# First cross attention: maxima from the high parts' 64 rows, as pairs of products in the two halves of the array's rows

### What does this kernel compute?

```python
q = jnp.einsum('bsc,hcd->bhsd', xn, wq)          # 16 heads of 32, 56 queries
k = jnp.einsum('btc,hcd->bhtd', yn, wk)          # 1500 keys, 64 channels of context
v = jnp.einsum('btc,hcd->bhtd', yn, wv)
a = jax.nn.softmax(jnp.einsum('bhsd,bhtd->bhst', q, k) * D ** (-0.5), axis=-1)
o = jnp.einsum('bhst,bhtd->bhsd', a, v)
```

### What does the change do?

In the first cross attention alone, a maximum is taken from the product of the high parts of queries and keys, over 64 rows, where before the product was over 128 rows and had the low part of the queries in it. (The maximum is only subtracted inside the softmax, so its low part does not enter the result.) The products come in pairs: the one of the pair takes its weights and its data from rows 0 to 63 (`Q`), the other from rows 64 to 127 (`QM`), each into a bank of its own; one semaphore increment follows the second. The pairs stand at every second score tile (`MAX_AT` of (2, 0, 2, 0) for (1, 1, 1, 1)), with two products ahead of the loop for three. The ring keeps its three banks. `Q` now has the high part in rows 0 to 63 and the low part in rows 64 to 127. In the part ahead of the loop the maxima no longer wait for the low parts, and on VectorE the four block reductions and the subtractions that make the low parts stand in another order. The second cross attention keeps its products (`MAX_SIDE` 1).

```diff
--- before.py
+++ after.py
@@ -653,7 +653,7 @@
         if n >= 2:
             pe.wait_ge(self.first_max, n - 1)
         for k in range(NKC):
-            rows, keys = self.layer.max_operands(0, b, k)
+            rows, keys = self.layer.max_operands(0, b, k, 0)
             last = nc.tensor.matmul(K.ps[0:BR, self.FIRST_BANKS[n % 2] + k, 0:KC], rows, keys, start=True, stop=True)
         last.then_inc(self.first_mm, 1)
@@ -662,19 +662,24 @@
         done = self.layer.MAX_FIRST + UNIT_MAX * w + sum(sum(n) for n in self.layer.MAX_AT[:k]) + sum(self.layer.MAX_AT[k][:i])
         return range(done, min(done + self.layer.MAX_AT[k][i], UNIT_MAX * (UNITS - 1)))
-    def pe_max(self, pe, n):
-        nc, K = self.K.nc, self.K
-        w, i = 1 + n // UNIT_MAX, n % UNIT_MAX
-        b, k = divmod(i, NKC)
-        if i == 0:
-            for r in self.layer.max_ready(w, b):
-                pe.wait_ge(*r)
-        if n >= len(self.MAX_BANKS):
-            pe.wait_ge(self.mx_read, n - len(self.MAX_BANKS) + 1)
-        rows, keys = self.layer.max_operands(w, b, k)
-        nc.tensor.matmul(K.ps[0:BR, self.MAX_BANKS[n % len(self.MAX_BANKS)], 0:KC], rows, keys, start=True, stop=True
-                         ).then_inc(self.mx_mm, 1)
+    def pe_max(self, pe, some):
+        nc, K, side = self.K.nc, self.K, self.layer.MAX_SIDE
+        for n0 in some[::side]:
+            last_n = n0 + side - 1
+            if n0 % UNIT_MAX == 0:
+                for r in self.layer.max_ready(1 + n0 // UNIT_MAX, 0):
+                    pe.wait_ge(*r)
+            if last_n >= len(self.MAX_BANKS):
+                pe.wait_ge(self.mx_read, last_n - len(self.MAX_BANKS) + 1)
+            for n in range(n0, n0 + side):
+                b, k = divmod(n % UNIT_MAX, NKC)
+                rows, keys = self.layer.max_operands(1 + n // UNIT_MAX, b, k, n % side)
+                last = nc.tensor.matmul(K.ps[0:BR, self.MAX_BANKS[n % len(self.MAX_BANKS)], 0:KC], rows, keys, start=True,
+                                        stop=True)
+            last.then_inc(self.mx_mm, side)
     def pe_max_rows(self, pe, w):
         nc, K = self.K.nc, self.K
@@ -729,16 +734,14 @@
         for st in range(STEPS):
             w, k = divmod(st, UNIT_STEPS)
             if st == 0:
-                for n in range(self.layer.MAX_FIRST):
-                    self.pe_max(pe, n)
+                self.pe_max(pe, range(self.layer.MAX_FIRST))
             for i in range(STEP_T):
                 self.pe_scores(pe, st, i)
                 at_end = (k, i) == (UNIT_STEPS - 1, STEP_T - 1) and w + 1 < UNITS
                 if at_end:
                     self.pe_max_rows(pe, w + 1)
                 else:
-                    for n in self.maxima(w, k, i):
-                        self.pe_max(pe, n)
+                    self.pe_max(pe, self.maxima(w, k, i))
                 for _ in range(self.jobs_at.count((st, i, 0))):
                     self.bg.pe(pe, 1)
@@ -878,7 +880,8 @@
-    MAX_FIRST, MAX_AT = 3, ((1, 1, 1, 1), (1, 1, 1, 1), (1, 1, 1, 1))
+    MAX_SIDE, MAX_FIRST, MAX_AT = 2, 2, ((2, 0, 2, 0), (2, 0, 2, 0), (2, 0, 2, 0))
     Q_BANKS, VB_BANK, O_BANKS, M_BANKS = (6, 7), 5, (0, 1), (5, 3, 2, 5)
     def __init__(self, K, WQT, WKM, w_loaded, xT, x_ready, wv, wv_last, wv_loaded, lny_g, lny_g_last, lny_b, oT, m_done, filled,
@@ -968,10 +971,11 @@
             nc.scalar.copy(self.by_head(K.Q, every, c, u), self.q_psum(every, c, u)).then_inc(self.qh_done, 1)
     def dve_queries(self, dve, c):
-        nc, K, low = self.K.nc, self.K, slice(0, 64)
+        nc, K, low = self.K.nc, self.K, slice(64, 128)
         dve.wait_ge(self.qh_done, NB * (c + 1))
         for u in range(NB):
+            dve.wait_ge(self.qm_done, NB * c + u + 1)
             q = self.by_head(K.Q, low, c, u)
             nc.vector.tensor_tensor(q, self.q_psum(low, c, u), q.bitcast(F32), ALU.subtract).then_inc(self.ql_done, 1)
@@ -991,20 +995,22 @@
     def max_ready(self, w, b):
-        return [(self.ql_done, NB * (b // 2) + 1 if w == 0 else NB * HEADS // 4)] + [self.high_ready] * self.unit(w)[0]
+        if w == 0:
+            return [(self.qh_done, NB * (b // 2) + 1)]
+        return [(self.qm_done, NB * HEADS // 4)] + [self.high_ready] * self.unit(w)[0]
     def scores_ready(self, w):
         if w == 0:
-            return [(self.qm_done, 2 * NB)] + self.filled
-        return [(self.qm_done, NB * HEADS // 4)] + [self.low_ready] * self.unit(w)[0]
+            return [(self.qm_done, 2 * NB), (self.ql_done, 2 * NB)] + self.filled
+        return [(self.qm_done, NB * HEADS // 4), (self.ql_done, NB * HEADS // 4)] + [self.low_ready] * self.unit(w)[0]
     def unit(self, w):
         return divmod(w, HEADS // UH)
-    def max_operands(self, w, b, k):
+    def max_operands(self, w, b, k, half):
         u, _ = self.unit(w)
-        c = UC * w + BR * b
-        return self.K.Q[:, c:c + BR], self.K.YH[:, KEYS * u + KC * k:KEYS * u + KC * k + KC]
+        c, rows, keys = UC * w + BR * b, slice(64 * half, 64 * half + 64), slice(KEYS * u + KC * k, KEYS * u + KC * k + KC)
+        return (self.K.QM if half else self.K.Q)[rows, c:c + BR], self.K.YH[rows, keys]
     def max_rows(self, w):
         return self.K.QM[0:NBLK, UC * w:UC * w + UC]
@@ -1094,7 +1100,7 @@
     UNITS_BY_ACT = range(UNITS - 1)
     FIRST_BLOCKS = (0, 2, 1, 3)
-    MAX_FIRST, MAX_AT = 3, ((1, 1, 1, 1), (1, 1, 1, 1), (1, 1, 1, 1))
+    MAX_SIDE, MAX_FIRST, MAX_AT = 1, 3, ((1, 1, 1, 1), (1, 1, 1, 1), (1, 1, 1, 1))
     G_HEADS = 4
     GC = G_HEADS * SQ
     Q_BANK = 6
@@ -1639,10 +1645,8 @@
             pe.wait_ge(bg.low_done, bg.lows[n_first])
             xa0.pe_first_max(pe, 0)
             xa0.pe_first_max(pe, 1)
-            pe.wait_ge(xl0.ql_done, 2 * NB)
+            xl0.pe_queries(pe, 2)
             xa0.pe_first_max(pe, 2)
-            xl0.pe_queries(pe, 2)
             xl0.pe_queries(pe, 3)
             xa0.pe_first_max(pe, 3)
@@ -1783,10 +1787,12 @@
             ln2.dve(dve, o, lambda: bg.dve_scale(dve, 1))
             ln_x2.dve(dve, o, lambda: bg.dve_scale(dve, 2))
             bg.dve(dve, NKC)
+            xa0.dve_first_max(dve, 0)
             xl0.dve_queries(dve, 0)
+            xa0.dve_first_max(dve, 1)
             xl0.dve_queries(dve, 1)
-            for b in range(NBLK):
-                xa0.dve_first_max(dve, b)
+            xa0.dve_first_max(dve, 2)
+            xa0.dve_first_max(dve, 3)
             xl0.dve_queries(dve, 2)
             xl0.dve_queries(dve, 3)
             xa0_out.dve_base(o)
```

### What does the profiler show before the change?

How to read it: one execution, slowest core, us unless ns; L and a number is a source line. 1 busy time by engine, 2 the same in 40 slices (tenths; PEclk the granted TensorE clock), 3 DMA queues, 4 the chain that set the end, 5 groups by cost and what they waited for, 6 DMA issues and landing times.

```text
span 203.7 us, 4368 instructions; the slowest of 8 cores (203.1 to 203.7 us)
## 1 busy us (share of the span) xinstructions
PE 192.6 (95%) x1749; PEld 148.9 (73%) x1749; DVE 111.9 (55%) x246; ACT 115.0 (56%) x282; POOL 54.5 (27%) x58
## 2 busy tenths in 40 slices
PE   8789999699999999999999999999999998989995
PEld 8766667567565665645389899899777786769994
DVE  5267778897674766601042272349798985023421
ACT  2238697266585476565343566522678777862662
POOL 5605646520099991000010400133000000103000
PEclk9999999999999999999999999999999999999999
DMA  7999950000000799967980000299300000000000
GB/s 114 275 234 286 363 161 0 2 0 3 0 0 5 151 189 219 210 140 216 325 283 4 5 0 0 72 225 373 159 3 0 3 3 2 3 3 0 0 3 11
DMA packets 3603, 20.60 MB, mean 101 GB/s; under 512 B 545, under 2 KB 1045, under 8 KB 2431
## 3 DMA queue, kind: packets, MB, share of 16 engines
q1 hardware_dynamic: 3583, 20.32, 37.4%
HBM read 15.65 MB, written 0.06 MB: 77 GB/s over the span
## 4 chain that ended last, share of the span: by engine, by line
PE 74%; DVE 8%; DMA 8%; ACT 5%; issue 2%; SPq 2%; POOL 1%
PE ps L1022 10%; DMA arena<-in_ctx 8%; PE ps L676 7%; PE ps L1308 7%; PE ps L1299 7%; PE ps L117 6%; PE ps L1015 6%; PE ps L1016 5%; PE ps L1222 5%; PE ps L1208 4%; PE ps L522 3%; DVE xa_MP L815 2%; PE ps L657 2%; PE ps L529 2%; PE ps L242 2%
## 5 line engine op out<-in xcount | busy, mean ns | idle before, releaser
L782 ACT ACTIVATE arena<-ps 125x448 f32<-125x448 f32 x96 | 47.8, 543 | 21.2 <-PE ps L1016 13.1
L815 DVE TENSOR_REDUCE xa_MP<-ps 112x1 f32<-112x500 f32 x72 | 44.8, 674 | 13.7 <-PE ps L676 13.2
L117 PE MATMUL ps<-minus_half 128*128 128x128 f32 x184 | 25.6, 287 | 1.1 <-POOL euler L1564 0.9
L117 PEld LDWEIGHTS ps<-minus_half 128*128 128x128 f32 x184 | 23.8, 201 | 2.5 <-issue 1.1
L1335 ACT ACTIVATE arena<-ps,consts 128x112 f32<-128x112 f32 x64 | 17.2, 358 | 12.2 <-PE ps L1308 12.2
L185 POOL TENSOR_TENSOR ln_rstd<-ln_var,minus_half 112x1 f32<-112x1 f32 x9 | 5.1, 568 | 61.2 <-DVE ln_var L169 61.2
L1022 PE MATMUL ps<-arena,ytw 125*64 125x448 f32 x96 | 20.6, 551 | 0.0
L1208 PE MATMUL ps<-Q,KS 128*125 128x224 f32 x96 | 18.3, 284 | 1.2 <-ACT Q L767 0.8
L1208 PEld LDWEIGHTS ps<-Q,KS 128*125 128x125 f32 x96 | 15.6, 186 | 5.2 <-issue 1.8
L1015 PE MATMUL ps<-Q,YH 128*125 128x448 f32 x48 | 18.8, 392 | 0.0
L1016 PE MATMUL ps<-QM,YLM 128*125 128x448 f32 x48 | 17.5, 365 | 0.0
(11 more groups left out here) (175 smaller groups left out, 294.5 us busy)
## 6 DMA issues: line engine op xcount, KB each, us to landing
W<-in_w SPq DMA_DIRECT2D x4, 2048.0 KB
KS<-W SPq DMA_DIRECT2D x12, 375.0 KB, 6.7
V<-in_fold SPq DMA_DIRECT2D x1, 1280.0 KB, 17.3
arena<-in_a SPq DMA_DIRECT2D x2, 512.0 KB, 12.3
arena<-in_a SPq DMA_DIRECT2D x1, 1024.0 KB, 6.1
arena<-in_a SPq DMA_DIRECT2D x3, 256.0 KB, 8.2
arena<-in_ctxT SPq DMA_DIRECT2D x1, 750.0 KB, 11.6
arena<-in_ctx SPq DMA_DIRECT2D x1, 672.0 KB
```

Source lines behind the costliest of these rows:

```text
L117: self.nc.tensor.matmul(self.ps[:, bank, 0:128], some, some, start=True, stop=True, skip_group_check=True)
L782: nc.scalar.activation(K.PT[:, st % 2, i, :], K.ps[0:TT, self.SCORE_BANKS[n % len(self.SCORE_BANKS)], 0:UC], ACT.Exp, scale=self.scale).th ...
L815: nc.vector.tensor_reduce(K.xa_MP[0:BR, i:i + 1], K.ps[0:BR, self.MAX_BANKS[n % len(self.MAX_BANKS)], 0:KC], axis=AX.X, op=ALU.max).then_i ...
```

### What were the times without the change?

| | |
|---|---|
| time, median of 3 runs | 206.09 us (205.32 to 206.29) |
| the profiled execution's own time | 205.54 us |
| its span, slowest core | 203.7 us (cores: 203.1 to 203.7) |
| TensorE busy | 192.6 us (95%), 1749 products |
| VectorE busy | 111.9 us (55%) |
| ScalarE busy | 115.0 us (56%) |
| GpSimd busy | 54.5 us (27%) |
| chain that ended last | TensorE 74%, VectorE 8%, DMA 8%, ScalarE 5% |
| granted TensorE clock | 1.00 on all cores |

### What was predicted before the run?

The prediction took TensorE to set the pace in the loop of the first cross attention. Its terms, -2.7 + 1.4 + 0.9 = -0.4 us, led to a forecast of 205.7 us, range 203.8 to 208.3.

### Faster or slower?

Change in run time: +5.4%.

The changed kernel took 216.82 us (median of 6 runs, 216.36 to 218.15) against 205.85 us for the kernel before beside it. The ratio is 1.0539, 95% interval 1.0498 to 1.0581: slower by 11 us. The forecast was 205.7 us, nothing clear of noise. The ratio leaves out one execution of the kernel before that took 231.65 us, in a slower state into which any kernel on all 8 cores falls now and then.

A forecast was written before the change was run, and what follows sets the result against it.

The forecast's parts named there:

- each pair saves 0.15 us: First cross attention's loop: two maximum products running at once save 0.15 us a pair, 2.7 us over 18 pairs.
- waits of 1.4 us for the ring of three banks, 0.9 in the first unit and 0.55 in the others: In the loop, a pair needs the previous pair's first reduction; waits of 0.9 and 0.55 us, 1.4 in all.
- the loop starts 0.9 us later: Ahead of the loop, low parts between VectorE's reductions end the work at about 45.4 us instead of 44.6.
- The rival, 208.4 us for products that do not overlap: In the loop, products on different rows do not overlap, saving vanishes, waits stay: 208.4 us; slower by over 0.5% got 0.28.

### Why was the prediction wrong?

**The main cause is the clock of TensorE, which the prediction had no term for.** It took all durations from a trace in which the granted clock is 1.00 throughout, and summed them as if it stayed so. In the changed kernel it fell to 0.50 from about 40 to 57 us on the slowest core. The part ahead of the loop became 4.6 us longer and the first unit of the loop 4.6 us longer, 9.2 of the 11.3 us of span. How much of that is the clock: the first unit took 19.74 us, the first 8 of them at half clock, and 16.23 us (44.66 to 60.89) on a core that ran the same loop at 1.00 throughout, so 3.5 us there. Ahead of the loop about 3.3 us, an estimate: the 4.75 us by which the way from the first query products to the transpose of the maxima grew (34.28 to 49.25 us, against 34.41 to 44.63), less the 1.45 us that the new order costs at full clock. Together some 7 of 11 us. Filling TensorE's idle time before the third query chunk with unread products held the clock at 1.000 on seven of eight cores and brought the kernel from 216.8 to 211.8 us. The kernel before already has such unread products at other waits (`keep_clock`, 184 products); the change made a new wait where there are none.

**Two things of the change bear on the fall, and each was seen to let the clock fall without the other's increase.** The stronger is the products over 64 rows. With nothing but the rows of the twelve first maxima changed in the kernel before, same waits and the same busy time (1.70 and 0.77 us in two windows of 2 us), the clock fell on seven of eight cores and the kernel took 210.05 us instead of 205.5. The other is idle time. With these products over all rows, 0.4 us more of waiting and the pairs in the loop, two of eight cores still lost the clock ahead of the loop, where no maximum was from 64 rows; five lost it among the first 64-row pairs, and the kernel took 211.63 us where its undisturbed cores stood 2.3 to 3.2 us above the kernel before. The changed kernel has both: first maxima from 64 rows, and 1.96 us of idle time in one piece where the kernel before had 0.30 and 1.24 us. That the length of the one idle piece decides was refuted: with 1.29 us as the longest and 64-row products the clock fell on six of eight cores. How the two add up, and why cores with the same program differ, is not shown. The Trainium skill (TensorE: Matmul & The Clock Gate, Part 1) says that the clock is set by how busy the engine has been recently; the runs agree as to idle time. They differ as to rows: equal busy time in the profile with half the rows gave another clock, and there the measurement decides.

**The step "each pair saves 0.15 us" had the wrong sign.** Right was that products on different halves of the rows run at once: both of a pair start at 58.98 us. The Trainium skill (TensorE: Matmul & The Clock Gate, Part 3: Packing small matmuls) says the same of different row groups, and here the trace agrees. Missed was the cost of the change of shape. Between full-row products the next weights are loaded behind the running product; at the change to 64 rows and back the load starts only with its own product. So a pair costs 0.60 us against 0.44 for two full products, and a single 64-row product between full ones costs 0.60 as well, against 0.22. The kernel before shows the same behind its value products, 0.30 us between two starts where 0.20 is usual, so the cost could have been read ahead. With single ones the second unit of the loop took 17.51 us at full clock, with pairs 14.52, in the kernel before 13.58. Three units with pairs cost 1.1, 0.9 and 1.1 us more (the first by the core that kept its clock), 3.1 us, where 2.7 us were to be saved.

**The step "waits of 1.4 us for the ring of three banks, 0.9 in the first unit and 0.55 in the others" was too small for the placement, and does not add to the pairs.** With full-row products in the change's places, at full clock, the three units took 1.9, 0.7 and 0.95 us more than before, 3.5 in all, no less than the 3.1 with 64-row pairs. So the places alone would cost what the loop lost, and the change of shape alone 2.9 (18 pairs at 0.16 us, an estimate); the two lie over each other, since the longer pairs fill time in which TensorE would have waited. Which would be left if the other were mended is not shown.

**The step "the loop starts 0.9 us later" was right in sign, and too small.** With the clock held at 1.00 by unread products the way from the first query products to the transpose grew from 10.2 to 12.55 us, of which 0.88 us is VectorE's wait for the added products: about 1.45 us. In that run the last of the four reductions waited 0.39 us for its products; the sum had the reductions back to back.

**The rival, 208.4 us for products that do not overlap,** named a wrong mechanism, and even at full clock the kernel would stand above it and above the range of 203.8 to 208.3: 205.85 us and the 1.45 and 3.1 us give 210.4, an estimate. With the old order ahead of the loop the two cores that kept their clock had spans of 206.9 and 207.4 us against 203.7.

### What carries over to other kernels?

Before a product is cut to part of the array's rows, look at its neighbours: a half-row product between full-row ones exposes two weight loads, here 0.38 us more than a full product, and a second one beside it only brings that back to 0.16 us for the pair. Where an engine's time comes from a trace at full clock, ask at each new wait and each lighter product whether the clock will hold, and read the granted clock of every core first when a small change costs per cents. Letting TensorE make its products ahead of a wait instead of behind it gained next to nothing (214.57 us with, 215.10 without): the idle time is the same, in one piece instead of two. And a new placement is worth a run by itself, with the old products in it: here it cost as much as what it was made for.

### What did the runs show of the hardware?

- Twelve float32r products over 64 rows instead of 128, equal in busy time, were enough to take the granted clock from 1.00 to 0.50 on seven of eight cores, in a stretch of 4 us with 1.5 us of idle time.
- Cores with the same program and the same waits differ: in one execution spans ran from 206.9 us at clock 1.000 to 213.6 us at 0.968, and the slowest sets the time.
- Two products on rows 0 to 63 and 64 to 127 start together; the weights of a product of another row shape than the one before are not loaded behind it, in either direction (0.60 us for one or for two such products, 0.22 for a full one). The load behind products with 64 columns of weights starts late in the same way (0.30 us to the next product instead of 0.20).
